# A fused decoder kernel: powers and scatters of the expert stage in pairs instead of one by one

## The chip, the cores and the metric

The kernel runs on one core of a Trainium2 chip. The time is the device time of one execution in microseconds (us), as the median of several runs. The engines are called PE (TensorE, matrix products), DVE (VectorE), ACT (ScalarE), POOL (GpSimd) and SP (SyncE, which starts transfers); each runs its own list of instructions in order and waits for the others by semaphores.

## The reference: what is computed

2048 tokens of 128 numbers pass through three layers, each followed by a layer norm over the sum with its input. The last layer is the one in question: each token goes to one of eight experts.

```python
def _layernorm(x, axis=-1, eps=1e-05):
    m = jnp.mean(x, axis=axis, keepdims=True)
    v = jnp.var(x, axis=axis, keepdims=True)
    return (x - m) / jnp.sqrt(v + eps)

# expert layer (e = 8 experts, d = 128, hidden 512)
logits = x @ Wr + br
idx = jnp.argmax(logits, axis=-1)
gates = softmax(logits)[idx]
for ei in range(e):
    h = gelu(xf @ W1[ei] + b1[ei])
    y = h @ W2[ei] + b2[ei]
    out = out + y * (gf * (idxf == ei))[:, None]

x = _layernorm(x + attn(x))          # token-to-parameter attention, 512 keys
x = _layernorm(x + xattn(x, ctx))    # cross attention, 16 heads
x = _layernorm(x + ffn(x))           # the expert layer
```

## The kernel before

The first two layers run tile by tile (128 tokens a tile). While the second does, each token's row, its gate and its number are scattered to a region of its expert in memory (`scatter`, line 518). Then a small table says for each of 23 tiles of 128 routed rows which expert it has and where it begins. The expert stage, from about 250 us on, works through these 23 tiles; some rows in them are padding, whose token number is out of range so that nothing is written for them.

The work of a tile is spread over the engines, each with a function `slot(i, u)` for tile `6*i + u` (the helper `tiles` calls it: the first six tiles written out, the next twelve as a loop of two rounds with six slots, the last five written out again). SP loads the rows (line 433). PE transposes them (L888), multiplies with the first weight matrix (L895) and, after the gelu on ACT (L1080), with the second (L904). DVE does the rest of the arithmetic, in this order in each slot for tile t:

- reads the expert number of tile t+4 into a register (line 1399), adds the bias to tile t's result (1426),
- aggregates the statistics of tile t-1 into mean and variance (1408, `bn_aggr`), copies the weights of tile t+4's expert (1404), adds epsilon to the variance of tile t-1 (1412),
- multiplies by the gate and adds the residual (1434), copies the token numbers (1438),
- normalises tile t-2 (1416), and takes the statistics of tile t (1442, `bn_stats`).

POOL has two things to do per tile: the inverse root of the variance as a power of -1/2 (line 557) over one column of 128 numbers, and the scatter of the normalised rows to the output by token number (line 548), an indirect transfer. Its slot for tile t is: scatter of tile t-2, then the power of tile t. So the power of a tile is ready well ahead of its normalise, which stands two slots after the tile on DVE, and the scatter of that tile follows one POOL operation later.

The semaphores between the two: `ve3_ok` (variance plus epsilon is there) lets the power start, `rs3_ok` (power done) the normalise, `o3_ok` (normalised) the scatter, and `out_ok[u]` (scatter landed) the token copy of the tile six further on, which reuses the buffer. The small tiles `r3`, `st3`, `mv3`, `rs3`, `ve3` have three buffers each and `ot` six. All of them are parts of one big tile, so the profile calls every one `kp_all`; go by the lines.

Of the kernel before, what the change touches and what calls it, by code (L numbers as in the profile page):

```python
# [2 lines left out]

# [3 lines left out]
ALU = mybir.AluOpType  # L26
# [12 lines left out]
def build_program(nc, x, ctx, key, value, wq, wk, wv, wo, bo, w1, b1, w2, b2, wr, br, out):  # L39
    B, L, D = x.shape  # L40
# [14 lines left out]
    U = 6  # L55
    TILES = NT + E - 1
    ROUNDS = -(-TILES // U)
    LAST = TILES - U * (ROUNDS - 1)
# [5 lines left out]
    GATE, TOKEN = D, D + 1  # L64
# [9 lines left out]
    with es:  # L74
# [14 lines left out]
        minus_half = sb("minus_half", [P, 4])  # L89
        eps = sb("eps", [P, 4])  # L90
# [107 lines left out]
        def part(*shape):  # L198

            size = math.prod(shape)  # L200
            at, taken[0] = taken[0], taken[0] + size
            assert taken[0] <= 2 * H * 256
            flat = kf[:, at:at + size]
            if len(shape) == 1:
                return flat
            if len(shape) == 2:
                return flat.rearrange("p (a n) -> p a n", n=shape[1])
            return flat.rearrange("p (a c n) -> p a c n", c=shape[1], n=shape[2])

        xs = part(U, ROW)  # L210
# [2 lines left out]
        xst = part(2, P)  # L213
        ht = part(2, FC, P)
        yb = part(2, D)
        r3 = part(3, D)
        st3 = part(3, 6)
        mv3 = part(3, 2)
        rs3 = part(3, 1)
        ve3 = part(3, 1)  # L220
        ot = part(U, D)


# [141 lines left out]
        def ahead(i, u, n):  # L365

            if isinstance(i, int) and U * i + u + n >= TILES:
                return None
            return i + (u + n) // U, (u + n) % U

        def back(i, u, n):

            return (i, u - n) if u >= n else (i - 1, u - n + U)
# [67 lines left out]
        def _(pl):  # L441
            g = nc.gpsimd
# [79 lines left out]
            def slot(p, s, last=False):  # L522
                if not (isinstance(p, int) and p == 0):
                    scatter(p - 1, s - 1)
                x1t_copy(p + 2, s)
                rstd(p)
# [18 lines left out]
            def scatter_out(i, u):  # L545

                waits_apart(pl, (o3_ok, U * i + u + 1))
                g.indirect_dma_start(out=of,  # L548
                                     out_offset=bass.IndirectOffsetOnAxis(ap=token[:, u, :].bitcast(U32), axis=0),
                                     in_=ot[:, u, :], in_offset=None, bounds_check=last_token,  # L550
                                     oob_is_err=False).then_inc(out_ok[u], 16)

            def slot(i, u):
                if not (isinstance(i, int) and U * i + u < 2):
                    scatter_out(*back(i, u, 2))
                pl.wait_ge(ve3_ok, U * i + u + 1)
                g.tensor_tensor(rs3[:, u % 3, :], ve3[:, u % 3, :], minus_half[:, 0:1], ALU.pow).then_inc(rs3_ok, 1)

            tiles(pl, slot)
            scatter_out(ROUNDS - 1, LAST - 2)  # L560
# [537 lines left out]
        def _(dve):  # L1098
# [306 lines left out]

            def scales3(i, u):
                waits_apart(dve, (st3_ok, U * i + u + 1))
                v.bn_aggr(mv3[:, u % 3, :], st3[:, u % 3, :]).then_inc(mv3_ok, 1)

            def add_eps3(i, u):  # L1410
                dve.wait_ge(mv3_ok, U * i + u + 1)
                v.tensor_tensor(ve3[:, u % 3, :], mv3[:, u % 3, 1:2], eps[:, 0:1], ALU.add).then_inc(ve3_ok, 1)

            def norm3(i, u):
                dve.wait_ge(rs3_ok, U * i + u + 1)
                v.tensor_scalar(ot[:, u, :], r3[:, u % 3, :], mv3[:, u % 3, 0:1], rs3[:, u % 3, :],
                                ALU.subtract, ALU.mult).then_inc(o3_ok, 1)

            def slot(i, u):

                t, b = U * i + u, u % 2
                after = ahead(i, u, 4)
                if after:
                    e = expert_load(*after)
                dve.wait_ge(y_ps, t + 1)
                v.tensor_tensor(yb[:, b, :], bank[4 + b][:, 0:D], ew[:, u, F + FC:EW], ALU.add).then_inc(yb_ok, 1)
                if not (isinstance(i, int) and t < 1):
                    scales3(*back(i, u, 1))
                if after:
                    expert_copy(*after, e)  # L1430
                if not (isinstance(i, int) and t < 1):
                    add_eps3(*back(i, u, 1))
                dve.wait_ge(yb_ok, t + 1)
                v.scalar_tensor_tensor(r3[:, u % 3, :], yb[:, b, :], xs[:, u, GATE:GATE + 1], xs[:, u, 0:D],
                                       ALU.mult, ALU.add).then_inc(r3_ok, 1)
                if not (isinstance(i, int) and i == 0):
                    dve.wait_ge(out_ok[u], 16 * i)
                v.tensor_copy(token[:, u, :], xs[:, u, TOKEN:TOKEN + 1]).then_inc(token_ok, 1)
                if not (isinstance(i, int) and t < 2):
                    norm3(*back(i, u, 2))  # L1440
                dve.wait_ge(r3_ok, t + 1)
                v.bn_stats(st3[:, u % 3, :], r3[:, u % 3, :]).then_inc(st3_ok, 1)

            for u in range(4):
                expert_copy(0, u, expert_load(0, u))
# [28 lines left out]
```

## Time and profile before

| | us |
|---|---|
| runs: median of 3, lowest, highest | 310.7, 310.15, 310.85 |
| profiled execution: span from first to last instruction | 310.3 |
| busy PE, DVE, ACT, POOL | 276.4, 223.0, 215.1, 88.5 |
| POOL scatters to the output (line 548): 23, mean of one | 24.2, 1.05 |
| POOL powers of this stage (line 557): 23, mean of one | 13.7, 0.60 |
| last scatter to the output starts | 305.87 |
| a scatter to the output, from issue to landing, median | 2.5 |

The profiled execution's own time is not listed apart from its span; the three runs of the table stand 0.15 us under to 0.55 over it. A row of a timeline gives the start, the duration, the engine and line, output and inputs with their shapes, and in brackets how long the engine was idle before and what ended it. "issue" there means that the profile shows nothing that the engine waited for. In the chain of waits, POOLq and DVEq are the engines' sequencers.

### The profile page before, as it was taken

To read this page: it belongs to the slowest core of one execution; us is meant where nothing else is said; L and a number is where in the kernel's file an instruction comes from. 1 tells how busy PE (TensorE), PEld (TensorE's weight loads), DVE (VectorE), ACT (ScalarE), POOL (GpSimd) and SP (SyncE) were. 2 spreads that over 40 slices of the span, in tenths; PEclk is the share of its full clock that TensorE was granted. 3 is DMA by queue.
4 is the path that set the end of the run, shared out by engine and by line. 5 is a ranking of instruction groups with operands and counts; after the bars stand their busy time and mean duration, and the time that the engine had idled before them with its cause. 6 is when DMAs were issued, how large, how long until landed. Compare 5 with 4: busy or idle time off the path is not lost.

```text
span 310.3 us, 7180 instructions
## 1 busy us (share of the span) xinstructions
PE 276.4 (89%) x2166; PEld 226.3 (73%) x2167; DVE 223.0 (72%) x739; ACT 215.1 (69%) x536; POOL 88.5 (29%) x148
## 2 busy tenths in 40 slices
PE   4999999999999999999999999999775179999940
PEld 3699998767679679678778777876464069999940
DVE  2357768366878978978978887887994527887861
ACT  2766459699987978978978978988462246666620
POOL 3014462000022022022112102202202204877884
PEclk9999999999999999999999999999997569999995
DMA  7899301000000000000000000000450021222100
GB/s 202 209 353 296 92 0 27 0 0 2 13 11 12 15 9 24 3 9 21 3 9 9 5 3 9 9 2 10 124 167 9 17 55 29 69 50 60 45 31 9
DMA packets 20171, 15.67 MB, mean 50 GB/s; under 512 B 4029, under 2 KB 17247, under 8 KB 20144
## 3 DMA queue, kind: packets, MB, share of 16 engines
q1 hardware_dynamic: 18896, 13.20, 15.7%
q0 software_dynamic: 1248, 2.14, 2.2%
q8 instruction: 14, 0.23, 0.3%
q14 instruction: 13, 0.11, 0.1%
HBM read 10.56 MB, written 5.22 MB: 51 GB/s over the span
## 4 chain that ended last, share of the span: by engine, by line
PE 69%; DVE 8%; issue 7%; POOL 6%; ACT 4%; DMA 2%; DVEq 1%; POOLq 1%; SPq 0%
PE b L748 10%; PE b L783 10%; PE b L699 6%; PE b L707 5%; PE b L700 4%; PE b L701 4%; PE b L709 4%; PE b L708 4%; PE b L760 4%; PE b L613 4%; PE b L895 3%; POOL out L548 2%; ACT z_all L363 2%; PE b L904 2%; PE b L589 2%
## 5 line engine op out<-in xcount | busy, mean ns | idle before, releaser
L363 ACT ACTIVATE z_all<-b 64x256 f32<-64x256 f32 x192 | 72.6, 378 | 6.7 <-PE b L709 3.4
L1001 ACT ACTIVATE kp_all<-b 128x512 f32<-128x512 f32 x64 | 38.2, 597 | 18.3 <-PE b L701 16.3
L518 POOL DMA_INDIRECT routed_rows<-row,posi x16 | 16.8, 1048 | 119.2 <-DVE posi L1283 118.8
L699 PE MATMUL b<-ctxt_hi,a_hi 96*128 96x256 f32 x128 | 39.7, 311 | 0.0
L1080 ACT ACTIVATE kp_all<-b,kp_all 128x128 f32<-128x128 f32 x92 | 26.3, 370 | 14.8 <-PE b L895 14.7
L700 PE MATMUL b<-ctxt_lo,a_hi 96*128 96x256 f32 x128 | 36.1, 282 | 0.0
L701 PE MATMUL b<-ctxt_hi,a_lo 96*128 96x256 f32 x128 | 35.9, 280 | 0.0
L783 PE MATMUL b<-z_all,pt_sb 128*64 128x128 f32 x512 | 32.9, 283 | 1.9 <-ACT pt_sb L1022 1.7
L783 PEld LDWEIGHTS b<-z_all,pt_sb 128*64 128x64 f32 x512 | 29.2, 142 | 6.0 <-issue 2.1
L363 DVE COPY z_all<-b 64x256 f32<-64x256 f32 x64 | 26.5, 414 | 9.2 <-PE b L709 8.5
L748 PE MATMUL b<-kp_all,x1t 128*64 128x512 f32 x128 | 31.0, 604 | 1.8 <-POOL x1t L504 1.5
L699 PEld LDWEIGHTS b<-ctxt_hi,a_hi 96*128 96x128 f32 x128 | 24.1, 189 | 8.8 <-ACT kp_all L1001 6.4
L707 PE MATMUL b<-b_hi,ctxt_hi 96*128 96x512 f32 x64 | 27.5, 430 | 0.4 <-ACT z_all L363 0.4
L548 POOL DMA_INDIRECT out<-kp_all x23 | 24.2, 1051 | 7.9 <-issue 7.9
L895 PE MATMUL b<-kp_all 128*128 128x128 f32 x184 | 26.2, 288 | 0.0
L709 PE MATMUL b<-b_hi,ctxt_lo 96*128 96x512 f32 x64 | 25.4, 397 | 0.0
L708 PE MATMUL b<-split,ctxt_hi 96*128 96x512 f32 x64 | 25.2, 393 | 0.0
L904 PE MATMUL b<-w_all,kp_all 128*128 x184 | 24.5, 276 | 0.4 <-ACT kp_all L1080 0.4
L700 PEld LDWEIGHTS b<-ctxt_lo,a_hi 96*128 96x128 f32 x128 | 24.1, 189 | 0.7
L701 PEld LDWEIGHTS b<-ctxt_hi,a_lo 96*128 96x128 f32 x128 | 24.1, 188 | 0.0
L895 PEld LDWEIGHTS b<-kp_all 128*128 128x128 f32 x184 | 23.6, 201 | 0.5 <-issue 0.2
L1213 DVE TENSOR_REDUCE smax<-b 128x16 f32<-128x1024 f32 x16 | 19.6, 1222 | 6.0 <-PE b L748 6.0
(152 smaller groups left out, 584.8 us busy)
## 6 DMA issues: line engine op xcount, KB each, us to landing
routed_rows<-pad_row SPq DMA_DIRECT2D x8, 264.0 KB, 3.7
ew_all<-in_L_ffn_W SPq DMA_DIRECT2D x1, 2048.0 KB, 12.2
kp_all<-routed_rows SPq DMA_DIRECT2D x23, 66.0 KB, 1.9
x_in<-in_x SPq DMA_DIRECT2D x4, 256.0 KB, 5.2
ctx_in<-in_ctx SPq DMA_DIRECT2D x8, 96.0 KB, 2.0
z_all<-in_L_xattn_Wq SPq DMA_DIRECT2D x1, 512.0 KB, 5.9
z_all<-in_L_xattn_Wo SPq DMA_DIRECT2D x1, 512.0 KB, 9.3
ew_all<-in_L_ffn_b SPq DMA_DIRECT2D x1, 512.0 KB, 13.5
```

The source lines that it names most:

```text
L363: return copy(z_all[L * h2:L * (h2 + 1), q, pair, b, 2 * four:2 * four + 2, :], src, *how)
L699: mm(half, ah, ctxt_hi[:, q, :], start=True, stop=False)
L700: mm(half, ah, ctxt_lo[:, q, :], start=False, stop=False)
L701: m = mm(half, al, ctxt_hi[:, q, :], start=False, stop=True)
L707: mm(o, hi, bh, start=True, stop=False)
L708: mm(o, hi, bl, start=False, stop=False)
L709: m = mm(o, lo, bh, start=False, stop=True)
L748: m = mm(bank[half][L * b:L * (b + 1), :].rearrange("q (h k) -> q h k", k=L), x1t[:, s % 2, L * b:L * (b + 1)], kp_all[:, q, 8 * half:8 * ...
L783: m = mm(o[L * b:L * (b + 1), :], pt_sb[:, c, L * b:L * (b + 1)], z_all[:, q, j, b, c, :], start=(c == 0), stop=(c == HP - 1))
L895: m = mm(bank[2 + u % 2][:, P * c:P * (c + 1)], ew[:, u, P * c:P * (c + 1)], xst[:, u % 2, :], start=True, stop=True)
L904: m = mm(bank[4 + u % 2][:, 0:D], ht[:, u % 2, c, :], w2_all[:, bass.ds(e, 1), c, :], start=(c == 0), stop=(c == FC - 1))
L1001: m = a(kp_all[:, q, 2 * g[2]:2 * g[2] + 2, :], bank.rearrange("p (c t) -> p c t", t=256), ACT.Copy)
```

## The change

One power now serves two tiles. On POOL, an even slot does nothing; an odd slot scatters the two tiles before the pair and then takes one power over two neighbouring columns. On DVE, an even slot has no normalise and an odd one has two. The last three tiles (20, 21, 22) keep a power and a normalise each, in the order power 20, scatter 19, power 21, scatter 20, power 22, scatter 21, scatter 22. The small tiles have six buffers now, so that two neighbours lie side by side. `pows_until` counts how many powers must be done before a tile can be normalised.

```diff
-        r3 = part(3, D)
-        st3 = part(3, 6)
-        mv3 = part(3, 2)
-        rs3 = part(3, 1)
-        ve3 = part(3, 1)
+        r3 = part(U, D)
+        st3 = part(U, 6)
+        mv3 = part(U, 2)
+        rs3 = part(U)
+        ve3 = part(U)
...
+        ALONE = LAST - 3
+        ALONE_FROM = U * (ROUNDS - 1) + ALONE
+        assert ALONE % 2 == 0 and U % 2 == 0
+
+        def pows_until(i, u):
+
+            t = U * i + u
+            if isinstance(i, int):
+                return t // 2 + 1 if t < ALONE_FROM else ALONE_FROM // 2 + t - ALONE_FROM + 1
+            return U // 2 * i + u // 2 + 1
+
+        def alone(i, u):
+
+            return isinstance(i, int) and U * i + u >= ALONE_FROM
...
+            def scale(i, u, n):
+                pl.wait_ge(ve3_ok, U * i + u + n)
+                g.tensor_tensor(rs3[:, u:u + n], ve3[:, u:u + n], minus_half[:, 0:n], ALU.pow).then_inc(rs3_ok, 1)
+
             def slot(i, u):
-                if not (isinstance(i, int) and U * i + u < 2):
-                    scatter_out(*back(i, u, 2))
-                pl.wait_ge(ve3_ok, U * i + u + 1)
-                g.tensor_tensor(rs3[:, u % 3, :], ve3[:, u % 3, :], minus_half[:, 0:1], ALU.pow).then_inc(rs3_ok, 1)
+                if alone(i, u):
+                    if u != ALONE + 1:
+                        scatter_out(*back(i, u, 2))
+                    scale(i, u, 1)
+                    if u == ALONE:
+                        scatter_out(*back(i, u, 1))
+                elif u % 2 == 1:
+                    if not (isinstance(i, int) and U * i + u < 3):
+                        scatter_out(*back(i, u, 3))
+                        scatter_out(*back(i, u, 2))
+                    scale(i, u - 1, 2)
...
             def norm3(i, u):
-                dve.wait_ge(rs3_ok, U * i + u + 1)
-                v.tensor_scalar(ot[:, u, :], r3[:, u % 3, :], mv3[:, u % 3, 0:1], rs3[:, u % 3, :],
+                dve.wait_ge(rs3_ok, pows_until(i, u))
+                v.tensor_scalar(ot[:, u, :], r3[:, u, :], mv3[:, u, 0:1], rs3[:, u:u + 1],
                                 ALU.subtract, ALU.mult).then_inc(o3_ok, 1)
...
-                if not (isinstance(i, int) and t < 2):
+                if alone(i, u) and u == ALONE + 2:
+                    norm3(*back(i, u, 2))
+                elif u % 2 == 1 and not (isinstance(i, int) and t < 3):
+                    norm3(*back(i, u, 3))
                     norm3(*back(i, u, 2))
```

POOL's order inside the loop, two of its six slots, before. `DMA out<-kp_all` is the scatter, `TENSOR_TENSOR kp_all<-kp_all,minus_half` the power, whose width is its last number.

```order
L548 DMA out<-kp_all 2048x128
L556 REGISTER_ALU
L557 TENSOR_TENSOR kp_all<-kp_all,minus_half 128x1
L548 DMA out<-kp_all 2048x128
L556 REGISTER_ALU
L557 TENSOR_TENSOR kp_all<-kp_all,minus_half 128x1
```

The same two slots now (lines 544 and 551 of the changed kernel are the scatter and the power):

```order
L283 REGISTER_ALU
L544 DMA out<-kp_all 2048x128 x2
L550 REGISTER_ALU
L551 TENSOR_TENSOR kp_all<-kp_all,minus_half 128x2
L283 REGISTER_ALU
```

Scatter and power took turns; now two scatters stand together, and one power over two columns behind them.

DVE's order in the last part of a slot of the loop, before: the residual, the token copy, the normalise (`TENSOR_SCALAR`), the statistics, then the load for the next slot.

```order
L1434 SCALAR_TENSOR_TENSOR kp_all<-kp_all 128x128
L1438 COPY kp_all<-kp_all 128x1
L1416 TENSOR_SCALAR kp_all<-kp_all 128x128
L1442 BN_STATS kp_all<-kp_all 128x6
L1399 ISA
L1399 TENSOR_LOAD expert_of
```

The same place now, from an even slot's residual to the end of the odd slot behind it:

```order
L1441 SCALAR_TENSOR_TENSOR kp_all<-kp_all 128x128
L1445 COPY kp_all<-kp_all 128x1
L1452 BN_STATS kp_all<-kp_all 128x6
L1406 ISA
L1406 TENSOR_LOAD expert_of
...
L1441 SCALAR_TENSOR_TENSOR kp_all<-kp_all 128x128
L1445 COPY kp_all<-kp_all 128x1
L1422 REGISTER_ALU
L1423 TENSOR_SCALAR kp_all<-kp_all 128x128 x2
L1452 BN_STATS kp_all<-kp_all 128x6
```

The even slot has lost its normalise and the odd one has two (`x2`), both ahead of that slot's statistics.

## Rows read from the trace of the kernel before

**Rows 1.** Stretch, us, busy PE, PEld, DVE, ACT, POOL (xcount), PE clock, DMA, GB/s.
```profile
282.00:295.00 13.00, 13.00 (x116) 12.86 (x115) 10.97 (x55) 8.68 (x34) 10.22 (x13) 1.00 0.19 51
295.00:306.00 11.00, 3.36 (x28) 2.98 (x27) 6.08 (x30) 1.85 (x7) 9.43 (x12) 0.80 0.09 27
```

**Rows 2.** Waits, 254 to 306 us: who for whom, us, times, longest.
```profile
DVE kp_all L1416 <- POOL kp_all L557: 3.5, 5, 1.4
...
POOL out L548 <- issue: 7.9, 23, 0.7
```

**Rows 3.** Chain of waits: start us, us, what.
```profile
290.49 0.50 issue
...
291.23 1.03 POOL out L548
```

**Rows 4.** GpSimd's timeline: start, us, instruction, shapes, [idle before].
```profile
274.40 1.02 POOL L548 DMA_INDIRECT out<-kp_all  x1 [0.68 <-issue]
...
289.26 1.03 POOL L548 DMA_INDIRECT out<-kp_all  x1 [0.33 <-issue]
...
291.23 1.03 POOL L548 DMA_INDIRECT out<-kp_all  x1 [0.33 <-issue]
...
302.72 1.02 POOL L548 DMA_INDIRECT out<-kp_all  x1 [0.18 <-issue]
303.78 0.58 POOL L557 TENSOR_TENSOR kp_all<-kp_all,minus_half 128x1 f32<-128x1 f32 x1
304.54 1.03 POOL L548 DMA_INDIRECT out<-kp_all  x1 [0.18 <-issue]
305.87 0.97 POOL L548 DMA_INDIRECT out<-kp_all  x1 [0.30 <-issue]
```

**Rows 5.** VectorE's timeline of the expert stage.
```profile
262.60 0.34 DVE L1416 TENSOR_SCALAR kp_all<-kp_all 128x128 f32<-128x128 f32 x1
...
271.10 0.29 DVE L1442 BATCH_NORM_STATS2 kp_all<-kp_all 128x6 f32<-128x128 f32 x1
272.14 0.29 DVE L1426 TENSOR_TENSOR kp_all<-b,kp_all 128x128 f32<-128x128 f32 x1 [0.75 <-PE b L904]
...
273.27 0.34 DVE L1416 TENSOR_SCALAR kp_all<-kp_all 128x128 f32<-128x128 f32 x1
273.52 0.29 DVE L1442 BATCH_NORM_STATS2 kp_all<-kp_all 128x6 f32<-128x128 f32 x1
274.13 0.29 DVE L1426 TENSOR_TENSOR kp_all<-b,kp_all 128x128 f32<-128x128 f32 x1 [0.32 <-issue]
...
286.17 0.34 DVE L1416 TENSOR_SCALAR kp_all<-kp_all 128x128 f32<-128x128 f32 x1
...
289.27 0.52 DVE L1404 COPY kp_all<-ew_all 128x644 f32 x1
...
290.11 0.33 DVE L1416 TENSOR_SCALAR kp_all<-kp_all 128x128 f32<-128x128 f32 x1
...
294.53 0.27 DVE L1426 TENSOR_TENSOR kp_all<-b,kp_all 128x128 f32<-128x128 f32 x1
...
295.33 0.34 DVE L1416 TENSOR_SCALAR kp_all<-kp_all 128x128 f32<-128x128 f32 x1
...
304.39 0.40 DVE L1416 TENSOR_SCALAR kp_all<-kp_all 128x128 f32<-128x128 f32 x1 [1.41 <-POOL kp_all L557]
```

**Rows 6.** The last routing scatter: VectorE's and GpSimd's timelines.
```profile
243.53 0.15 DVE L1283 CAST posi<-posf 128x1 int32<-128x1 f32 x1
...
244.49 0.97 POOL L518 DMA_INDIRECT routed_rows<-row,posi  x1 [2.15 <-DVE posi L1283]
```

**Rows 7.** GpSimd's powers by line: ns min/median/max, starts, forms.
```profile
L486 POOL TENSOR_TENSOR rs<-ve,minus_half x4: 1017/1017/1018, 24.7 to 45.3; 128x4 f32<-128x4 f32 x4
...
L557 POOL TENSOR_TENSOR kp_all<-kp_all,minus_half x23: 577/582/733, 258.7 to 303.8; 128x1 f32<-128x1 f32 x23
```

**Rows 8.** TensorE's timeline: second layer of tile 19.
```profile
292.47 1.06 PE L904 MATMUL b<-w_all,kp_all 128*128 x8
```

More of the change, by code:

```diff
@@ L1407, in scales3 @@
                 waits_apart(dve, (st3_ok, U * i + u + 1))
-                v.bn_aggr(mv3[:, u % 3, :], st3[:, u % 3, :]).then_inc(mv3_ok, 1)
+                v.bn_aggr(mv3[:, u, :], st3[:, u, :]).then_inc(mv3_ok, 1)
             def add_eps3(i, u):
                 dve.wait_ge(mv3_ok, U * i + u + 1)
-                v.tensor_tensor(ve3[:, u % 3, :], mv3[:, u % 3, 1:2], eps[:, 0:1], ALU.add).then_inc(ve3_ok, 1)
+                v.tensor_tensor(ve3[:, u:u + 1], mv3[:, u, 1:2], eps[:, 0:1], ALU.add).then_inc(ve3_ok, 1)
             def norm3(i, u):
-                dve.wait_ge(rs3_ok, U * i + u + 1)
-                v.tensor_scalar(ot[:, u, :], r3[:, u % 3, :], mv3[:, u % 3, 0:1], rs3[:, u % 3, :],
+                dve.wait_ge(rs3_ok, pows_until(i, u))
+                v.tensor_scalar(ot[:, u, :], r3[:, u, :], mv3[:, u, 0:1], rs3[:, u:u + 1],
                                 ALU.subtract, ALU.mult).then_inc(o3_ok, 1)
@@ L1433, in slot @@
                 dve.wait_ge(yb_ok, t + 1)
-                v.scalar_tensor_tensor(r3[:, u % 3, :], yb[:, b, :], xs[:, u, GATE:GATE + 1], xs[:, u, 0:D],
+                v.scalar_tensor_tensor(r3[:, u, :], yb[:, b, :], xs[:, u, GATE:GATE + 1], xs[:, u, 0:D],
                                        ALU.mult, ALU.add).then_inc(r3_ok, 1)
@@ L1438, in slot @@
                 v.tensor_copy(token[:, u, :], xs[:, u, TOKEN:TOKEN + 1]).then_inc(token_ok, 1)
-                if not (isinstance(i, int) and t < 2):
+                if alone(i, u) and u == ALONE + 2:
+                    norm3(*back(i, u, 2))
+                elif u % 2 == 1 and not (isinstance(i, int) and t < 3):
+                    norm3(*back(i, u, 3))
                     norm3(*back(i, u, 2))
                 dve.wait_ge(r3_ok, t + 1)
-                v.bn_stats(st3[:, u % 3, :], r3[:, u % 3, :]).then_inc(st3_ok, 1)
+                v.bn_stats(st3[:, u, :], r3[:, u, :]).then_inc(st3_ok, 1)
             for u in range(4):
```

## The prediction

> **What bounds the kernel now.** I read the busy shares by stretch first [rows 1]. Up to 295 us the expert stage, 23 tiles, runs full on TensorE (13.00 us of 13); in the last 11 us TensorE has 3.36 us of work left and GpSimd 9.43. The stage ends with GpSimd. The waits [rows 2] say who waits: VectorE loses 3.5 us in five waits of the normalise (line 1416) for GpSimd's power (line 557), and GpSimd's scatters (line 548) stand idle 7.9 us for "issue", which sounds like nothing. The chain of waits goes through GpSimd all the way from 283 us to the end; a piece of it stands in [rows 3]. Read so far, GpSimd has too much to do and fewer powers must help.
>
> The timelines show that this holds only in the tail. Hold each scatter against the normalise that feeds it [rows 4, 5]. Tile 14 is normalised at 290.11 for 0.33 us, its scatter starts at 291.23: 0.79 after the end. Tile 6: 273.27 + 0.34, scatter at 274.40: again 0.79. The idle time behind the power ahead of it differs (0.33 and 0.68, in brackets), the distance to the normalise does not. So up to 295 us a scatter is released by its normalise and answers 0.79 us late; the chain has 0.50 of it as "issue" from 290.49 on, 0.05 behind the normalise's end [rows 3]. The scatter of the routing stage does the same: its index is ready at 243.53 + 0.15, it starts at 244.49, 0.81 later [rows 6]. In the tail the input is there in time, and one tile costs GpSimd 304.54 - 302.72 = 1.82 us: scatter 1.02, then 0.04, power 0.58, then 0.18. In the loop VectorE's pitch is (290.11 - 286.17)/2 = 1.97 us. GpSimd had 0.15 us per tile in hand, and it could spend the 0.79 on a power and a scatter of other tiles.
>
> **The change, part by part.** It makes 13 powers of 23 (20 tiles in ten pairs, three alone); the ten are two columns wide. A power over one column takes 0.58, over four 1.017 [rows 7]; that is 0.15 a column more, so two cost 0.73, and a pair saves 2 x 0.58 - 0.73 = 0.43 us of GpSimd's time. No matmul, copy or load changes; the deeper small buffers cost no instruction.
>
> What it moves costs more. In the loop GpSimd's order is now scatter, scatter, power; on VectorE both normalises stand in the odd slot behind the wait for that power. A pair's scatters need its normalises, the next power stands behind these scatters in GpSimd's queue, and the next pair's normalises need that power. This closes a ring, run once per pair, with nothing on GpSimd to fill the 0.79. Its parts: a normalise that has waited, 0.40 (at 304.39 in [rows 5]); 0.79 to its scatter; the scatter, 1.03; the gap to the second scatter; 1.03; 0.03 to the power; 0.73; 0.04 to the next normalise (a power ends at 303.78 + 0.58 = 304.36, its normalise starts at 304.39). Two scatters in a row occur once in this stage, at its end: 304.54 + 1.03 = 305.57, the next at 305.87, 0.30 between. From below the gap is bounded by the 0.04 at which a power follows a scatter, from above by the whole 0.79, if the second can't be prepared while the first runs. I take 0.30, the only row of the thing itself. Ring: 0.40 + 0.79 + 1.03 + 0.30 + 1.03 + 0.03 + 0.73 + 0.04 = 4.35 us per pair against VectorE's 3.94. Behind the waiting normalises stand, on VectorE, the statistics of that slot's tile, the next load of an expert number and the next tile's bias: all slip along.
>
> The sum. The first two normalises fall in tile 3's slot, where one stands now at 262.60 [rows 5]. Tile 18's is nine rings later: 262.60 + 9 x 4.35 = 301.75. In one ring VectorE is late by itself: slot 8 starts 272.14 - 271.10 = 1.04 after the statistics ahead of it, slot 9 only 274.13 - 273.52 = 0.61. There the normalise of tile 4 at 271.30, 0.65 to the statistics, 1.04, 1.13 of slot 8 without a normalise, 0.61 and 1.13 (273.27 - 272.14) give 275.86 where the ring alone gives 275.65: 0.21 more. Other loop edges lie under the ring. So tile 18 at 301.96. From there: 0.40 + 0.79 + 1.03 = 2.22 for its scatter; three times a power (0.03 + 0.58) and a scatter (0.18 + 1.03), 5.46; then the gap of 0.30. The last scatter starts at 301.96 + 7.98 = 309.94 instead of 305.87: 4.1 us later. What follows it stays as it is. The profiled execution's span of 310.3 becomes 314.4; the runs' median, 310.7, lies 0.4 above that span, and with the same 0.4 I come to 314.8 us.
>
> What costs nothing, and under what: TensorE has 3.36 us of work in the last 11 [rows 1], so it can slip by the 4 us that VectorE's end slips. Row loads start behind the token copy, ahead of the normalises of their slot. A scatter has to land before the token copy of the tile six on, three slots or 6 us behind its start. If one of these covers failed, TensorE would be held up in the loop and its delay would add to the 4.1.
>
> Two rules of the Trainium skill bear on the ring, one each way. The row on the first: the expert copy at 289.27 (0.52 us) lies wholly inside the scatter at 289.26, which takes 1.03; the tail's scatters, without a copy, take 1.02 and 1.03 [rows 4, 5]. The Trainium skill, page "SBUF — State Buffer", section "A bandwidth-pool intuition that's wrong (but worth ruling out)", has a DMA whose descriptors GpSimd writes stand still while VectorE copies between places in SBUF. The trace does not agree with it here (1.03 against 1.02).
> The Trainium skill, page "Perfetto Trace Analysis", section "DMA Instruction — SWDGE (GPSIMD)", lets the sequencer fetch the next instruction once one is in the wait queue. No row of two scatters whose inputs had both long been ready exists here; by that rule alone the gap would be 0.04 and the time that of B below.
>
> **Rivals.**
> B, the ring all but fits. With a gap of 0.04 the ring is 4.09, with a two-column power of 0.58 besides 3.94, VectorE's own pitch. Then only the tail loses: normalises 16 and 17 at 295.33 [rows 5], scatters from 295.33 + 0.34 + 0.79 = 296.46 to 298.56, power to 299.17, tile 18 at 299.21, and 7.98 - 0.26 = 7.72: the last scatter at 306.93, +1.1. With the gap alone the sum is 10 x 0.26 less than mine, +1.5, and up to 1 more for loop edges that come out from under the ring. B as 312.4. For it: both values are allowed by rows. Against it: 0.30 and 1.017 are measured.
>
> C, faster. GpSimd's own work was the bound behind 283 us, as the chain says, and the 0.79 is paid beside other work: an answer after 0.1 instead. The ring is 3.66, so VectorE does not wait for it, and slot 19 could start when TensorE has its tile (292.47 + 1.06 [rows 8]) and not at 294.53 [rows 5], 0.9 earlier. Normalises at 294.4, scatters 294.9 to 297.2, power to 297.9, then 7.3 less up to 0.3: the last at about 305.1. 309.9. Against it: the 0.79 stands in every pair of rows I compared.
>
> D, no change: the same quick answer, slot 19 where it is. Scatters from 295.77 to 298.13, power to 298.89, 0.04 and 7.29: 306.2, +0.35, 311.0.
>
> E, much slower: the second scatter's preparation starts only behind the first. Gap 0.79, ring 4.84, ten times 0.49 more: 319.7. Against it: 0.30 in the one row there is.
>
> F, slower through VectorE's copies: a scatter stands still for as long as an expert copy (0.52) runs beside it. One such meeting per ring adds 9 x 0.52 = 4.7: 319.5. Against it the 1.03 at 289.26. It is the Trainium skill's rule of the page "SBUF — State Buffer" at work.
>
> That the change does not do what it says can be left out: GpSimd's order has one two-column power behind two scatters.
>
> **How the numbers follow.** My forecast A, the ring above VectorE's pitch, 0.57, with its own range of 313.0 to 316.4 (gap 0.12 to 0.46). B 0.20, C 0.07, D 0.08, E 0.05, F 0.03. What a measurement of this kernel can't tell from no change is 0.2%, 0.6 us. Faster is C, 0.07; same is D, 0.08; slower the rest, 0.85. The range leaves out C, D, most of E and F: 311.8 to 317.0.
>
> **What would show it.** In the changed kernel's GpSimd timeline: two scatters 1.33 apart, a power of 0.73, then about 1.2 us of idle time ahead of the next scatter, and pairs 4.35 apart from tile 2 on. On VectorE the normalise waits for the power in nearly every odd slot, and the wait row of line 1416's successor grows from 3.5 us to over 5. In the tail 1.82 per tile, as before. Wrong if pairs come at VectorE's 3.94 (B), a scatter starts 0.1 behind its normalise (C, D), scatters stand 1.8 apart (E), or one lasts 1.5 (F).

## The result: 1.6% slower, and the profile after

| | before | after |
|---|---|---|
| median of the runs of this comparison, us | 310.77 (310.15 to 312.53, 4 runs) | 316.6 (315.38 to 317.48, 4 runs) |
| profiled execution's span, us | 310.3 | 315.1 |
| last scatter to the output starts | 305.87 | 310.60 |
| busy GpSimd (POOL), us | 88.5 | 84.6 |

The ratio after to before is 1.0158, with a 95% interval of 1.0117 to 1.02; on 310.77 that is 4.9 us (3.6 to 6.2). Three readings of the loss agree within their spread: 4.7 us at the last scatter, 4.8 in the span, 4.9 by the ratio; the bare difference of the two medians is 5.8. The forecast was 314.8, the loss 4.1. Executions of one kernel fall into two groups some 2 us apart (of the kernel before, in the runs beside the first experiment, 310.4 to 311.5 and 312.4 to 313.2), and a trace can be of either, so kernels are compared below by the length of the expert stage as well. The profiled execution of after took 316.83 us, 1.7 more than its span, and the other three runs lie 1.8 above theirs.

The page of after, its first lines and the group of the scatters (x is the count; then busy us, mean ns | idle us before them and what ended it):

```profile
span 315.1 us, 7172 instructions
...
PE 276.6 (88%) x2166; PEld 226.3 (72%) x2167; DVE 224.2 (71%) x739; ACT 215.2 (68%) x536; POOL 84.6 (27%) x138
...
L544 POOL DMA_INDIRECT out<-kp_all x23 | 24.0, 1044 | 16.9 <-DVE kp_all L1423 13.3 <-issue 3.6
```

GpSimd has 3.9 us less to do than before, as meant. The scatters' idle time rose from 7.9 us [rows 2] to 16.9, and 13.3 of it now has a name: the normalise. The waits of after, 254 to 312 us (who for whom: us, times, longest):

```profile
POOL out L544 <- DVE kp_all L1423: 13.3, 10, 2.4
...
DVE kp_all L1423 <- POOL kp_all L551: 8.1, 10, 1.6
...
POOL out L544 <- issue: 3.6, 13, 0.3
```

The normalise's wait for the power grew from 3.5 us [rows 2] to 8.1: seven of its ten waits are those of pairs, three those of the single tiles at the end. Two lines that wait for each other are the ring. Here it is in GpSimd's timeline, from the loop and from its end (start, us, instruction, shapes, [idle before]):

```profile
268.21 1.03 POOL L544 DMA_INDIRECT out<-kp_all  x1 [1.17 <-DVE kp_all L1423]
269.54 0.98 POOL L544 DMA_INDIRECT out<-kp_all  x1 [0.30 <-issue]
270.53 1.00 POOL L551 TENSOR_TENSOR kp_all<-kp_all,minus_half 128x2 f32<-128x2 f32 x1
272.71 1.03 POOL L544 DMA_INDIRECT out<-kp_all  x1 [1.17 <-DVE kp_all L1423]
...
275.04 0.75 POOL L551 TENSOR_TENSOR kp_all<-kp_all,minus_half 128x2 f32<-128x2 f32 x1
277.06 1.03 POOL L544 DMA_INDIRECT out<-kp_all  x1 [1.27 <-DVE kp_all L1423]
...
294.88 1.33 POOL L544 DMA_INDIRECT out<-kp_all  x1 [1.18 <-DVE kp_all L1423]
...
299.49 1.02 POOL L544 DMA_INDIRECT out<-kp_all  x1 [1.17 <-DVE kp_all L1423]
300.82 1.04 POOL L544 DMA_INDIRECT out<-kp_all  x1 [0.30 <-issue]
301.88 0.74 POOL L551 TENSOR_TENSOR kp_all<-kp_all,minus_half 128x2 f32<-128x2 f32 x1
303.79 1.03 POOL L544 DMA_INDIRECT out<-kp_all  x1 [1.17 <-DVE kp_all L1423]
...
310.60 0.97 POOL L544 DMA_INDIRECT out<-kp_all  x1 [0.30 <-issue]
```

Read a pair from its first scatter: scatter 1.03, gap 0.30, scatter 0.98, power 0.74, and then 1.17 us in which GpSimd does nothing. Of nine pairs with a power ahead of them four show that idle time at 1.17 and three at 1.18 (the other two, 1.27 and 1.38), against the 0.33 and 0.68 of single scatters before [rows 4]. The pairs stand 4.50, 4.35 and (at the end) 4.30 us apart; over eight of them the mean is (303.79 - 268.21)/8 = 4.45, where VectorE's own pitch is 3.94.

The lengths of the powers are not all alike. VectorE's timeline of after says why; these are some of its copies of expert weights, each near the start of a power or of a scatter:

```profile
270.45 0.50 DVE L1411 COPY kp_all<-ew_all 128x644 f32 x1
...
275.12 0.50 DVE L1411 COPY kp_all<-ew_all 128x644 f32 x1
...
277.06 0.53 DVE L1411 COPY kp_all<-ew_all 128x644 f32 x1
...
279.10 0.60 DVE L1411 COPY kp_all<-ew_all 128x644 f32 x1
...
288.17 0.57 DVE L1411 COPY kp_all<-ew_all 128x644 f32 x1
...
294.85 0.47 DVE L1411 COPY kp_all<-ew_all 128x644 f32 x1
```

and GpSimd's powers at those of 279.10 and 288.17:

```profile
279.38 0.89 POOL L551 TENSOR_TENSOR kp_all<-kp_all,minus_half 128x2 f32<-128x2 f32 x1
...
288.34 0.97 POOL L551 TENSOR_TENSOR kp_all<-kp_all,minus_half 128x2 f32<-128x2 f32 x1
```

A power that starts while a copy runs is long: 1.00 at 270.53, 0.89, 0.97 (and 0.88 at 292.82). Its end is the copy's end plus 0.57 or 0.58 each time: 270.45 + 0.50 and 271.53, 279.70 and 280.27, 288.74 and 289.31. The power at 275.04 starts 0.08 ahead of its copy and takes 0.75. The prediction had no term for this.

Scatters meet copies too. The one at 294.88 starts 0.03 behind a copy and takes 1.33; the copy takes 0.47. The one at 277.06 starts together with a copy and takes its 1.03; the copy takes 0.53. The trace of before has the long form as well, in its first scatter:

```profile
261.84 1.35 POOL L548 DMA_INDIRECT out<-kp_all  x1 [0.71 <-issue]
```

```profile
261.83 0.47 DVE L1404 COPY kp_all<-ew_all 128x644 f32 x1
```

The prediction read only the row at 289.26, where the copy starts 0.01 behind the scatter.

### The profile page after: what moved, and what is told of

Read it like the earlier page. It is cut to its first block, busy times and chain, and to the rows that moved or that the text cites. A ratio compares the mean times of both kernels' runs of the same rounds, so it can differ in the third digit from the quotient of the medians.

```text
span 315.1 us, 7172 instructions
## 1 busy us (share of the span) xinstructions
PE 276.6 (88%) x2166; PEld 226.3 (72%) x2167; DVE 224.2 (71%) x739; ACT 215.2 (68%) x536; POOL 84.6 (27%) x138
## 4 chain that ended last, share of the span: by engine, by line
PE 70%; POOL 7%; issue 7%; DVE 7%; ACT 4%; DMA 2%; POOLq 1%; DVEq 0%; SPq 0%; ACTq 0%
PE b L755 10%; PE b L790 10%; PE b L706 6%; PE b L714 5%; PE b L707 4%; PE b L708 4%; PE b L716 4%; PE b L715 4%; PE b L902 4%; PE b L767 4%; PE b L620 3%; POOL out L544 3%; PE b L911 3%; ACT z_all L344 2%; POOL kp_all L551 2%
## 5 line engine op out<-in xcount | busy, mean ns | idle before, releaser
L544 POOL DMA_INDIRECT out<-kp_all x23 | 24.0, 1044 | 16.9 <-DVE kp_all L1423 13.3
```

## Experiments

The theory of the prediction: the ring normalise, two scatters, power runs slower than VectorE's pitch, and the whole loss comes from it. Its rivals by now: the loss comes from VectorE's bunched work (two normalises in one slot, none in the other), or from the tail alone. To compare traces I use the length of the stage, from the start of the power that covers tile 1 (alone before, with tile 0 after) to the start of the last scatter: before 305.87 - 260.55 = 45.32 us, after 310.60 - 260.46 = 50.14, so 4.8 more. Unless said otherwise a kernel is the changed one with the edit shown.

**Open the ring: the power ahead of the two scatters**

```diff
                 elif u % 2 == 1:
+                    scale(i, u - 1, 2)
                     if not (isinstance(i, int) and U * i + u < 3):
                         scatter_out(*back(i, u, 3))
                         scatter_out(*back(i, u, 2))
-                    scale(i, u - 1, 2)
```

The last three tiles are ordered likewise (power 20, scatters 18 and 19, power 21, scatter 20, and so on).

> The changed kernel with one thing moved: on GpSimd the power of a pair stands ahead of the two scatters, not behind them (in the tail: power 20, scatters 18 and 19, power 21, scatter 20, power 22, scatters 21 and 22). Same instructions, same number of wide powers, same pairs of scatters and of normalises. Theory R (ring: normalise, 0.79, two scatters, power, normalise): the ring is cut, the normalise no longer waits for the power in the loop, pairs come at VectorE's pitch (3.9 to 4.1 us) instead of 4.4; what is left is a tail of two scatters more. Last scatter about 2 us later than before the change: 312.8 us, some 3 us faster than the changed kernel. Rival W (the work itself: the wide powers, two scatters in a row, the two engines blocking each other): nothing of that has changed, so 316 us or more, and the pitch stays at 4.4.

Measured: 313.88 us (311.71 to 314.7), ratio to before 1.0069 (1.0037 to 1.0102), stage 46.69. GpSimd's timeline of this kernel:

```profile
272.01 0.76 POOL L551 TENSOR_TENSOR kp_all<-kp_all,minus_half 128x2 f32<-128x2 f32 x1 [1.05 <-DVE kp_all L1421]
272.97 1.02 POOL L544 DMA_INDIRECT out<-kp_all  x1 [0.20 <-issue]
274.30 0.99 POOL L544 DMA_INDIRECT out<-kp_all  x1 [0.30 <-issue]
275.88 0.76 POOL L551 TENSOR_TENSOR kp_all<-kp_all,minus_half 128x2 f32<-128x2 f32 x1 [0.59 <-DVE kp_all L1421]
```

The same instructions in another order, and the power waits for a variance (L1421 here), the scatters for nothing but the power ahead of them. 3.4 of the stage's 4.8 us are gone (by the ratios to before 2.8 of 4.9): these were the ring's. The variances of tiles 4 to 17 now come no slower than before (264.92 to 292.27, 27.35 us; before 266.00 to 293.68, 27.68). The remaining 1.4 us lie in the tail: from the variance of tile 17 to the last scatter before takes 12.2 us, here 13.9, since in pairs, behind the power, nine scatters are still to do by then instead of seven. The kernel stays 0.7% slower than the one before.

**Two powers of one column for one of two**

```diff
-                g.tensor_tensor(rs3[:, u:u + n], ve3[:, u:u + n], minus_half[:, 0:n], ALU.pow).then_inc(rs3_ok, 1)
+                for c in range(u, u + n - 1):
+                    g.tensor_tensor(rs3[:, c:c + 1], ve3[:, c:c + 1], minus_half[:, 0:1], ALU.pow).then_inc(rs3_ok, 1)
+                g.tensor_tensor(rs3[:, u + n - 1:u + n], ve3[:, u + n - 1:u + n], minus_half[:, 0:1], ALU.pow
+                                ).then_inc(rs3_ok, 1)
...
```

> The changed kernel with the two-column power of each pair done as two powers of one column, one behind the other; waits for both. Theory R: the ring grows by 2 x 0.58 + 0.03 - 0.74 = 0.45 us per pair, ten times: about 4 us slower than the changed kernel, 320.5 us. Rival W, in the form that the wide power is what costs (it lasted up to 1.0 us): faster or the same, 314 to 316.5. A third theory, that GpSimd is far from any bound and VectorE's two normalises in one slot are what costs, expects no change, 316.5.

Measured: 319.52 us (318.52 to 320.73), ratio 1.0257 (1.0191 to 1.0323), stage 52.96. The ring at its end:

```profile
302.23 1.03 POOL L544 DMA_INDIRECT out<-kp_all  x1 [1.18 <-DVE kp_all L1426]
303.57 1.04 POOL L544 DMA_INDIRECT out<-kp_all  x1 [0.30 <-issue]
304.62 0.59 POOL L552 TENSOR_TENSOR kp_all<-kp_all,minus_half 128x1 f32<-128x1 f32 x1
305.17 0.56 POOL L553 TENSOR_TENSOR kp_all<-kp_all,minus_half 128x1 f32<-128x1 f32 x1
306.90 1.04 POOL L544 DMA_INDIRECT out<-kp_all  x1 [1.18 <-DVE kp_all L1426]
```

0.37 us more of powers make a ring of 4.67 for 4.30, and 2.8 us more in the stage. I had expected 0.45 a ring and 4 us in all; the second power starts 0.55 behind the first, and over nine rings the growth is 0.32 each. What GpSimd has to do counts here nearly in full, while in the kernel before it had 0.15 us a tile in hand.

**A small expert copy**

```diff
-                v.tensor_copy(ew[:, u, :], ew_all[:, bass.ds(e, 1), :]).then_inc(ew_ok, 1)
+                v.tensor_copy(ew[:, u, 0:8], ew_all[:, bass.ds(e, 1), 0:8]).then_inc(ew_ok, 1)
```

The experts' weights beyond these 8 numbers are left out of the copy.

> The changed kernel with the copy of the expert's weights on VectorE cut to 8 of 644 columns: the experts' weights are left out of the result, all other work and every wait is there. VectorE's slots get about 0.4 us shorter. Theory R: the ring does not hold the copy, so the pair pitch on GpSimd stays at about 4.35 and the time falls only by what the copies added to powers and scatters that met them (powers of 0.88 to 1.00 become 0.74, scatters of 1.15 to 1.33 become 1.03, about 1.2 us in all): 315.0 to 316.0 us. If VectorE's work is what sets the pace, 20 copies x 0.4 us = 8 us are saved: 308 us. If the long powers have another cause than the copy, they stay.

Measured: 315.53 us (315.25 to 316.35), ratio 1.0142 (1.0084 to 1.02), stage 48.53. GpSimd's timeline of this kernel:

```profile
280.85 1.02 POOL L544 DMA_INDIRECT out<-kp_all  x1 [1.17 <-DVE kp_all L1423]
282.18 0.98 POOL L544 DMA_INDIRECT out<-kp_all  x1 [0.30 <-issue]
283.17 0.74 POOL L551 TENSOR_TENSOR kp_all<-kp_all,minus_half 128x2 f32<-128x2 f32 x1
285.08 1.02 POOL L544 DMA_INDIRECT out<-kp_all  x1 [1.17 <-DVE kp_all L1423]
```

VectorE has some 0.3 us less to do in each of 19 slots, about 6 us in all, and were it the pace, most of this would have gone. The median fell by 1.1 us, which the two intervals do not tell from nothing; the stage fell by 1.6. The ring is now the same nearly every time, 4.23 to 4.34, mean (302.21 - 268.09)/8 = 4.27: this is the ring without the copy. The 1.6 us are what meetings with the copy, and two rings where VectorE is late, cost in after. One power is still long, 0.92 at 266.00: it starts with VectorE's residual (266.01 for 0.35) and ends 0.56 behind it, so the copy is not the only operation of VectorE that does this.

**Who holds the scatter back after its normalise**

The idle 1.17 has the first normalise in it and 0.79 more. In the kernels so far the wait for the normalise is an instruction of its own ahead of the scatter (`waits_apart`). Two edits move that wait. The first gives it to a one-column add on GpSimd:

```diff
...
-                waits_apart(pl, (o3_ok, U * i + u + 1))
+                pl.wait_ge(o3_ok, U * i + u + 1)
+                wait(pl, flag_ok, U * i + u)
+                g.tensor_tensor(flag[:, :], eps[:, 0:1], eps[:, 0:1], ALU.add).then_inc(flag_ok, 1)
```

> The changed kernel with a one-column add on GpSimd ahead of each scatter, which carries the wait for the normalise itself; the scatter behind it has nothing to wait for. In the changed kernel the wait for the normalise is an instruction of its own ahead of the scatter. Theory R1: the 0.79 is time in which GpSimd's sequencer, held by that separate wait, prepares the scatter only afterwards; with the add as the waiting instruction it prepares it meanwhile. Then the add starts 0.1 behind the normalise as a power does behind its input, takes about 0.2, and the scatter follows 0.2 later: 0.5 instead of 0.79, some 0.3 less in each ring, while the second add makes the gap between the scatters longer by 0.1 to 0.2, and the tail's tiles too. In all 0 to 2 us faster than the changed kernel, 314.5 to 316.5. Theory R2, the 0.79 belongs to a scatter that can't be prepared before its input is there: from the normalise's end to the scatter 0.9 to 1.1 and 318 to 320 us.

Measured: 314.89 us (314.48 to 317.26), ratio 1.0142 (1.0092 to 1.0193), stage 48.99. Timeline, GpSimd:

```profile
300.18 0.22 POOL L546 TENSOR_TENSOR flag<-eps 128x1 f32<-128x1 f32 x1 [0.46 <-DVE kp_all L1426]
300.57 1.03 POOL L547 DMA_INDIRECT out<-kp_all  x1 [0.17 <-POOL flag L546]
```

The normalise of this pair starts at 299.76, so the scatter follows 0.81 behind it where it was 1.14, though an instruction more stands between them.

The second lets the scatter itself carry the wait, outside the loop alone:

```diff
-                waits_apart(pl, (o3_ok, U * i + u + 1))
+                if isinstance(i, int):
+                    pl.wait_ge(o3_ok, U * i + u + 1)
+                else:
+                    waits_apart(pl, (o3_ok, U * i + u + 1))
```

> The changed kernel, where the scatter instruction carries the wait for the normalise itself, in the eleven scatters that stand outside the loop (tiles 0 to 3 and 16 to 22); in the loop the wait stays an instruction of its own. One trace holds both forms. Theory R1 (the separate wait holds the sequencer): outside the loop the first scatter of a pair starts 0.1 to 0.3 behind the end of its normalise, inside it 0.79 as before; four rings lose 0.5 to 0.7 each, 1.5 to 2.5 us in all, 314 to 315.3 us. Theory R2 (the 0.79 belongs to the scatter): 0.79 in both forms, and 316.5 us.

Measured: 314.56 us (313.41 to 316.08), ratio 1.0123 (1.0074 to 1.0172), stage 48.36. GpSimd's timeline, a pair in the loop and two behind it:

```profile
279.15 1.14 POOL L547 DMA_INDIRECT out<-kp_all  x1 [1.17 <-DVE kp_all L1426]
...
296.62 1.03 POOL L547 DMA_INDIRECT out<-kp_all  x1 [0.67 <-DVE kp_all L1426]
297.95 0.98 POOL L547 DMA_INDIRECT out<-kp_all  x1 [0.30 <-issue]
298.94 0.74 POOL L554 TENSOR_TENSOR kp_all<-kp_all,minus_half 128x2 f32<-128x2 f32 x1
300.36 1.03 POOL L547 DMA_INDIRECT out<-kp_all  x1 [0.67 <-DVE kp_all L1426]
```

1.17 in the loop, where the wait is still apart, and 0.67 behind it, in one kernel. That this is the wait's doing and not the loop's, after shows: behind its loop, with the wait apart, the idle time is 1.17 as well (299.49 above). So of the 0.79 that I had read off as the scatter's own answer, 0.50 belongs to the wait that stands ahead of it as an instruction of its own, and 0.30 to the scatter. The ring behind the loop is 3.74, below VectorE's 3.94.

**Pairs in the tail only**

The kernel before, with shared powers for tiles 18 and 19 and for 21 and 22 alone; up to tile 17 one power, one normalise and one scatter stand in each slot. GpSimd's new slots:

```diff
+                if t in (20, 21):
+                    scatter_out(*back(i, u, 3))
+                    if t == 20:
+                        scale(i, u, 1)
+                elif t == 22:
+                    scatter_out(*back(i, u, 3))
                     scale(i, u - 1, 2)
+                elif t == 19:
+                    scale(i, u - 1, 2)
...
```

> The kernel before, with a shared power only where GpSimd is really behind: tiles 18 and 19, and tiles 21 and 22. All other tiles keep their own power, scatter and normalise in turns. GpSimd's order in the last round: scatter 16, power 18+19, scatter 17, power 20, scatters 18 and 19, power 21+22, scatters 20, 21, 22. Theory R: no ring in the loop, so VectorE keeps its pitch; in the tail, which GpSimd's own time bounds, two powers of 0.58 go and 0.16 comes twice, and two gaps between scatters of 0.30 instead of 0.18 come in: 0.4 to 0.6 us faster than the kernel before, 310.3 us. Rival W (pairs cost by themselves): slower than before by 0.5 us a pair, 311.8.

Measured: 310.44 us (310.06 to 312.62), ratio 0.9989 (0.9962 to 1.0016), stage 44.60, 0.7 less than before. The trace has about what two shared powers save, 0.43 each, less two longer gaps between scatters; the times can't tell it from nothing. From the power of tile 1 to the scatter of tile 14, where both kernels do the same, this trace takes 30.67 us (259.31 to 289.98) and that of before 30.68 (260.55 to 291.23), so lengths within the stage can be compared from trace to trace.

**Only the powers in pairs**

Ten shared powers as in after, but normalises and scatters one per slot, three slots behind their tile instead of two:

```diff
+                if t == 22:
+                    scatter_out(*back(i, u, 3))
+                    scatter_out(*back(i, u, 2))
+                elif t is None or t >= 3:
+                    scatter_out(*back(i, u, 3))
                 if alone(i, u):
...
                 elif u % 2 == 1:
...
                     scale(i, u - 1, 2)
```

> The changed kernel's pairs of powers kept (ten two-column powers), but normalises and scatters one per slot again, each three slots behind its tile: GpSimd's order is scatter, scatter, power as before, but the second scatter's normalise stands in the next slot. Theory R: the pair is not late to anything, since each scatter waits for one normalise of its own slot and the next power's normalise stands a slot later; VectorE keeps its pitch in the loop; the tail is one tile longer. Last scatter 1.0 us later than before, 311.8 us. Rival W (wide powers and batches cost by themselves): 316 us.

Measured: 313.27 us (311.41 to 314.52), ratio 1.0061 (1.0033 to 1.009), stage 46.63. The normalise waits for a power four times, all behind 299 us; VectorE's waits of this kernel:

```profile
DVE kp_all L1422 <- POOL kp_all L551: 4.1, 4, 2.7
```

So a shared power alone does not make the ring, nor does GpSimd's order of two scatters and a power, which is the same here. But the two scatters are now of different pairs, and only one of them stands between a pair's first normalise and the next power. The run changes two things at once, one normalise per slot and a slot more between a tile and its normalise, and does not say what each is worth. What is left is 0.4 us over tiles 4 to 17 (28.12 us for 27.68) and 0.9 from there to the last scatter (13.06 for 12.19), where one tile more is still to do.

**The loop written out**

If the ring is below VectorE's pitch without the separate wait, both orders deserve a run without it. So far the scatters of the loop had it, where the count depends on the round; with the 23 tiles written out every count is a number. The kernel before, so:

```diff
-            for u in range(U):
-                slot(0, u)
-            with eng.Fori(1, ROUNDS - 1) as i:
-                for u in range(U):
-                    slot(i, u)
-            for u in range(LAST):
-                slot(ROUNDS - 1, u)
+            for t in range(TILES):
+                slot(t // U, t % U)
...
-                waits_apart(pl, (o3_ok, U * i + u + 1))
+                pl.wait_ge(o3_ok, U * i + u + 1)
```

> The kernel before with all 23 tiles of the expert stage written out (no loop) and the wait for the normalise carried by the scatter itself; powers one by one. Theory R: what GpSimd needs per tile is 1.82 us in the rows without a loop, TensorE 1.89, so the stage runs at 1.89 instead of 1.97 to 2.04 with slower edges. From the first scatter on: 22 steps at about 1.85 instead of 44.0 us in all, 41 us: about 3 us faster than the kernel before, 307.5 to 308.5 us. If the loop's registers and branches cost nothing, no change, 310.7. If fetching the longer program stalls the engines: slower.

Measured: 307.08 us (306.89 to 307.2), ratio 0.9865 (0.9817 to 0.9912), stage 41.78: the fastest of all, 1.3% below before. GpSimd's timeline:

```profile
286.25 1.06 POOL L543 DMA_INDIRECT out<-kp_all  x1 [0.20 <-issue]
...
288.14 1.06 POOL L543 DMA_INDIRECT out<-kp_all  x1 [0.19 <-issue]
```

A tile takes 1.89 us, and VectorE waits for TensorE in every tile (waits of this kernel):

```profile
DVE kp_all L1421 <- PE b L899: 12.4, 23, 4.9
```

The same two edits to the changed kernel:

> The changed kernel (ten pairs) written out, the scatter with its own wait. Theory R: the ring is now 0.34 to 0.40 for the normalise, 0.3 to the scatter, 1.03, 0.30, 0.98, 0.02, 0.74 and 0.04: 3.74 us per pair, as in the two rings of the last round of the run with own waits, and TensorE's pair is 3.78. So the ring no longer sets the pace in the middle and the loss goes: the last scatter about where it is in the written-out kernel with single powers or up to 1.5 us behind it because of its tail, 308.5 to 310.5 us. If pairs cost by themselves (wide powers that meet a copy, two scatters in a row), it stays 4 to 5 us slower than the written-out kernel with single powers: 312.5.

Measured: 310.5 us (310.12 to 312.34), ratio 0.9989 (0.9958 to 1.002), stage 44.89, 3.1 more than the other order written out. GpSimd's timeline:

```profile
273.76 1.03 POOL L539 DMA_INDIRECT out<-kp_all  x1 [0.67 <-DVE kp_all L1418]
275.10 0.97 POOL L539 DMA_INDIRECT out<-kp_all  x1 [0.30 <-issue]
276.08 0.98 POOL L546 TENSOR_TENSOR kp_all<-kp_all,minus_half 128x2 f32<-128x2 f32 x1
277.74 1.02 POOL L539 DMA_INDIRECT out<-kp_all  x1 [0.67 <-DVE kp_all L1418]
```

and the copy on VectorE:

```profile
275.98 0.51 DVE L1406 COPY kp_all<-ew_all 128x644 f32 x1
```

The idle time is 0.67 in every pair, but each power in this stretch starts 0.1 us into the copy and takes 0.98 for 0.74: its end at 277.06 is the copy's end at 276.49 plus 0.57. The ring locks itself to that meeting at 3.97. Later, where no copy meets it, it is 3.73. I had expected 3.74, below TensorE's pair of 3.78, and missed by the meeting. The ring is the smaller part of the 3.1 us: from the first scatter to that of tile 16 it costs 1.3 (261.71 to 293.38 for 259.69 to 290.04). The other 1.9 are there at the first scatter, 2.69 us behind the power of tile 1 here and 0.79 in the other kernel, since a pair's normalises wait for tile 3's slot (the tail is 0.1 shorter).

Pairs in the tail only, written out likewise:

> The kernel with shared powers only in the tail (tiles 18 and 19, 21 and 22), written out and with the scatter's own wait like the one above. Theory R: GpSimd is behind in the tail there too, so the two wide powers save what they saved with the loop, 0.4 to 0.7 us against the same kernel with single powers: 307.0 to 308.0 us, the fastest of all.

Measured: 308.07 us (307.79 to 310.19), ratio 0.9909 (0.9876 to 0.9941), stage 42.64, 0.9 more than without these pairs. GpSimd's timeline:

```profile
292.90 0.76 POOL L546 TENSOR_TENSOR kp_all<-kp_all,minus_half 128x2 f32<-128x2 f32 x1 [1.71 <-DVE kp_all L1419]
```

GpSimd is no longer behind when the tail comes, and the shared power makes it stand 1.71 us for the second variance. My expectation had the saving and not the wait.

Last, which of the two edits gave the gain: written out, with the wait still apart.

> The kernel before with its 23 tiles written out, but each scatter's wait for its normalise left an instruction of its own ahead of it, as in the kernel before. The written-out kernel whose scatters carry that wait themselves stood at 307.08 us, its first power of tile 1 at 258.90 and its last scatter at 300.68. Theory, the missing loop gives the 3.7 us: a scatter then starts 0.79 behind its normalise's end instead of 0.30, but scatter and power alone need 1.82 us per tile and TensorE's pitch is 1.89, so GpSimd still fits, a phase of 0.5 later that the tail, where inputs are there in time, swallows in part: last scatter at 300.7 to 301.2, 307.1 to 307.6 us. Rival, the wait inside the scatter gives it: with the separate wait GpSimd's slots fall back to the 1.97 us of the loop, 23 x 0.08 = 1.8 us, and more at the ends: 309 to 310.7 us.

Measured: 308.17 us (307.93 to 308.33), ratio 0.9892 (0.9851 to 0.9933), stage 42.30. Its timeline:

```profile
287.52 1.10 POOL L543 DMA_INDIRECT out<-kp_all  x1 [0.18 <-issue]
...
289.41 1.11 POOL L543 DMA_INDIRECT out<-kp_all  x1 [0.18 <-issue]
```

Of the 3.5 us in the stage the missing loop gave 3.0 and the scatter's own wait 0.5. Writing out takes the branches from every engine and turns every count of a round into a number; which of these, on which engine, gave the 3.0 was not separated. The pace is TensorE's 1.89 here too. The time is 0.6 above the range that I gave, 0.5 of it from ahead of the first power, which comes at 259.43 here and at 258.90 there; that part I can't explain.

## Why the prediction came out as it did

The mechanism was the one that happened, and it was shown, not only argued: with the same instructions in another order the ring and 3.4 of 4.8 us vanish, and with a longer power each ring, and the time, grows. Step by step:

- *GpSimd is not the bound up to 295 us.* Right as far as seen: it lost 3.9 us of work and the kernel became slower.
- *Parts of the ring.* From the power's end to the scatter I had 0.04 + 0.40 + 0.79 = 1.23; it is 1.17. The second scatter of a pair takes 0.98 where I took 1.03. The gap of 0.30 stood in all ten pairs, the two-column power takes 0.74 to 0.76 alone (0.73 predicted). By these terms the ring is 4.25 against the predicted 4.35; with the small copy it measured 4.27.
- *The step that failed: VectorE's copy at no cost.* From one row, a scatter of 1.03 beside a copy [rows 4, 5], I put the meeting of GpSimd with VectorE's copy at nothing, though the same trace has a scatter of 1.35 beside a copy, at 261.84. For the power I had no such row, and did not ask. Four of the powers took 1.00, 0.89, 0.97 and 0.88, together 0.78 us more than 0.74 each; three first scatters took 1.35, 1.15 and 1.33, another 0.74. With 0.3 for two rings in which VectorE itself came late (idle 1.27 and 1.38; I had 0.21 for one) that makes 1.8 of the 1.9 us by which nine rings, 302.65 - 262.51 = 40.14, exceed 9 x 4.25. This is why tile 18 was normalised at 302.65 and not at 301.96. That the miss is only 0.7 is in part luck: nine rings taken 0.10 too long hide 0.9 of it. The four long powers are shown to be VectorE's doing by the runs with the small copy (one of nine still long, beside another operation) and written out (the same meeting every time, the same end). The long scatters follow a pattern too. Three times in after a copy is listed 0.01 to 0.03 ahead of a scatter: twice the scatter is held (1.35 and 1.33, ending 0.89 to 0.90 behind the copy) and the copy is short (0.46, 0.47), once, at 290.50, the scatter takes 1.02 and the copy 0.53. The 1.15 at 281.45 has a copy that starts 0.53 behind it. What decides who is held stays open.
- *The tail.* 7.98 us predicted from the last shared normalise to the last scatter, 310.60 - 302.65 = 7.95 measured, with 1.82 to 1.83 per tile.
- *From span to time.* I put 0.4 between the span and the runs' median, but the runs of before beside the experiments lie 1.7 to 1.8 above their own spans, so the profiled execution of before, with a span of 310.3, took some 312.1 by estimate and was slower than the three runs that I set it against. The loss of 4.1 does not hang on this. The time does: of the 1.8 us by which the forecast of 314.8 lies below 316.6, 0.7 to 0.8 are in the loss and the rest is in which executions the two medians hold.

The rivals. B, a ring that fits, fell by the gap: 0.30 in every pair. The Trainium skill, page "Perfetto Trace Analysis", section "DMA Instruction — SWDGE (GPSIMD)", says that the next instruction is fetched once one is in the wait queue; for two scatters in a row the 0.04 that I took from it does not show, 0.30 does. C and D, an answer after 0.1, fell by the idle 1.17; yet the 0.79 was no property of the scatter, and with its wait on itself the ring is 3.74. E, the gap of 0.79, fell in the same rows. F was too simple, but it had the right pair of engines: it made a scatter stand still for a copy in each ring, nine times 0.52, and what did wait were four powers, by 0.14 to 0.26, and three first scatters, by 0.12 to 0.32.
The Trainium skill, page "SBUF — State Buffer", section "A bandwidth-pool intuition that's wrong (but worth ruling out)", says that GpSimd's work is held until VectorE's copy ends. For the powers that begin inside a copy the traces agree in the main: they end 0.57 to 0.58 after it, where such a power alone takes 0.74. Of the scatters the same holds for those that start behind a copy of 0.46 or 0.47, which end about 0.9 after it; most others take 1.02 or 1.03 with a copy beside them.

## What to carry to other kernels

Merging small operations of two tiles saves their overhead, but it also joins the tiles' fates: draw the loop of who waits for whom, add up its parts with every answer time, and compare it with the pace, before counting what the engine saves. If there must be such a loop, put the merged operation ahead of the work that only drains, as the run with the power first did; it gave back 3.4 of 4.8 us and not all. And before the order of work is tuned, see what a hardware loop and its separate waits cost: here writing it out gave 3.0 us and the scatters' waits 0.5, while the best order of powers within the loop gave 0.7 in the stage against the kernel before.

## What the runs showed of the hardware

- A wait that is an instruction of its own ahead of an indirect scatter costs 0.50 us: behind the loop the idle time is 1.17 with it (after) and 0.67 with the wait on the scatter. What is left from the normalise's end to the scatter is 0.30 us, the same as between two scatters whose inputs are there.
- A two-column power on GpSimd that starts inside VectorE's copy of 128x644 numbers ends 0.57 to 0.58 us behind the copy; one that starts 0.08 us ahead of the copy takes its 0.75, and that copy its 0.50.
- A scatter that starts 0.25 or 0.26 us behind a copy of 0.46 or 0.47 ends 0.89 to 0.91 behind the copy: in the written-out kernel with the wait apart this happens to fifteen scatters in a row, which take 1.10 or 1.11 for 1.03. One whose copy starts 0.47 to 0.50 behind it takes 1.06 to 1.08, as sixteen do in the written-out kernel with the scatter's own wait.
- Six-tile rounds as a hardware loop: before, the variances come 1.90 us apart ahead of the loop and 1.97 to 2.01 inside, with four single steps of 2.2 to 2.8 (266.00 to 268.44, 278.84 to 281.62). Written out they are 1.89 to 1.90 apart up to tile 17; over tiles 4 to 17 that is 27.68 against 24.64 us.
